# Expert 3 of the first mixture computed in split form, with two high halves of weights made by VectorE

**Profiler page.** The page is one execution under the profiler, slowest core; times in us unless marked ns, Lnnn a source line. Parts: engine busy times, 40 slices in busy tenths (PEclk is TensorE's granted clock), DMA queues, the critical chain, the costliest instruction groups (busy, mean ns, idle before and its releaser), DMA issues.

```text
span 102.5 us, 2096 instructions; the slowest of 8 cores (101.0 to 102.5 us)
## 1 busy us (share of the span) xinstructions
PE 94.1 (92%) x718; PEld 87.4 (85%) x718; DVE 74.7 (73%) x253; ACT 72.1 (70%) x155; POOL 13.9 (14%) x28
## 2 busy tenths in 40 slices
PE   5999976999999999999979999999999999898890
PEld 5977876999999998789847999999999979786680
DVE  4647497379977999927783899878898495754852
ACT  5663389998677992978685668877777555968650
POOL 1000000000800000039900000001565200000000
PEclk9999999999999999999999999999999999999999
DMA  2799999981330000000000000047000000000001
GB/s 75 163 309 259 337 366 278 308 331 36 88 67 2 6 0 0 0 6 0 0 0 0 0 3 0 3 96 269 0 0 3 6 0 0 0 0 6 0 0 51
DMA packets 2634, 7.87 MB, mean 77 GB/s; under 512 B 304, under 2 KB 832, under 8 KB 2496
## 3 DMA queue, kind: packets, MB, share of 16 engines
q1 hardware_dynamic: 2624, 7.73, 24.9%
HBM read 7.59 MB, written 0.15 MB: 75 GB/s over the span
## 4 chain that ended last, share of the span: by engine, by line
PE 56%; DVE 17%; DMA 11%; ACT 7%; issue 5%; SPq 3%; DVEq 0%
DMA w_raw<-w 11%; PE z L912 7%; PE z L915 6%; PE z L918 6%; PE y L983 3%; PE y L915 3%; PE y L912 3%; PE y L918 3%; DVE xh L531 2%; DVE w_lo L641 2%; PE SF L983 2%; PE y L996 2%; DVE stat L519 2%; DVE mv L523 1%; DVE x_res L653 1%
## 5 line engine op out<-in xcount | busy, mean ns | idle before, releaser
L403 ACT ACTIVATE h<-z,early_params 128x256 f32<-128x256 f32 x72 | 30.0, 474 | 7.4 <-PE z L918 7.1
L912 PE MATMUL z<-xT_hi,w_hi 128*128 128x256 f32 x72 | 21.5, 299 | 1.7 <-DVE w_lo L641 1.7
L918 PE MATMUL z<-xT_hi,w_lo 128*128 128x256 f32 x72 | 20.3, 282 | 0.2 <-DVE w_lo L641 0.2
L915 PE MATMUL z<-xT_lo,w_hi 128*128 128x256 f32 x72 | 20.2, 280 | 0.0
L629 DVE TENSOR_TENSOR h_lo<-h,h_hi 128x512 fp32r<-128x512 f32 x20 | 15.8, 791 | 3.0 <-ACT h_hi L412 1.4
L912 PEld LDWEIGHTS z<-xT_hi,w_hi 128*128 128x128 f32 x72 | 13.6, 189 | 2.6 <-DVE w_lo L641 2.1
L918 PEld LDWEIGHTS z<-xT_hi,w_lo 128*128 128x128 f32 x72 | 13.5, 188 | 0.4 <-DVE w_lo L641 0.4
L915 PEld LDWEIGHTS z<-xT_lo,w_hi 128*128 128x128 f32 x72 | 13.6, 189 | 0.1
L641 DVE TENSOR_TENSOR w_lo<-w_raw,w_hi 128x512 fp32r<-128x512 f32 x16 | 10.8, 684 | 3.5 <-ACT w_hi L417 3.4
L417 ACT ACTIVATE w_hi<-w_raw 128x512 fp32r<-128x512 f32 x15 | 9.7, 646 | 2.8 <-DMA w_raw<-w 2.8
L326 POOL TENSOR_TENSOR acc<-acc,weighted 128x256 f32<-128x256 f32 x6 | 5.3, 883 | 23.5 <-DVE weighted L691 23.3
(11 more groups left out here) (242 smaller groups left out, 200.6 us busy)
## 6 DMA issues: line engine op xcount, KB each, us to landing
w_raw<-w SPq DMA_DIRECT2D x8, 512.0 KB, 11.6
side_params<-side SPq DMA_DIRECT2D x1, 1221.0 KB, 18.6
w_bc<-w_rows SPq DMA_DIRECT2D x2, 384.0 KB, 5.3
w_raw<-w SPq DMA_DIRECT2D x2, 256.0 KB, 5.1
w_bc<-w_rows SPq DMA_DIRECT2D x1, 512.0 KB, 4.3
early_params<-early SPq DMA_DIRECT2D x1, 171.0 KB, 2.3
x_res<-x SPq DMA_DIRECT2D x1, 128.0 KB, 2.0
out<-x_res SPq DMA_DIRECT2D x2, 64.0 KB, 1.6
```

The source lines that it names most:

```text
L403: last = act.activation(h[n % H_BUFS][:, n2 * TOK:(n2 + 1) * TOK], z[n % Z_BANKS][:, n2 * TOK:(n2 + 1) * TOK], ACT.Silu, bias=bias1(q, i + ...
L912: pe.matmul(dst, hi, m_hi, start=start, stop=False)
L915: pe.matmul(dst, hi, m_lo, start=False, stop=False)
L918: return pe.matmul(dst, lo, m_hi, start=False, stop=stop)
```

**Old kernel.**

| what | before |
|---|---|
| time, median of 3 (range) | 105.61 us (104.25 to 106.17) |
| the profiled execution: time / span of its slowest core | 104.25 / 102.5 us |
| TensorE (PE) busy | 94.1 us, 92% |
| VectorE (DVE) busy | 74.7 us, 73% |
| ScalarE (ACT) busy | 72.1 us, 70% |
| share of the chain that ended last: PE / DVE / DMA / ACT | 56% / 17% / 11% / 7% |

**Reference program.**

```python
x = x + 0.5 * _L0_ffn_ref(_layernorm(x), ...)    # first mixture of experts
x = x + _L0_attn_ref(_layernorm(x), ...)         # state space block
x = x + 0.5 * _L0_ffn_ref(_layernorm(x), ...)    # second mixture, same weights
...
def _L0_ffn_ref(x, ...):                         # C = 128, I = 512, E = 8, K = 2
    logits = relu(xf @ Wr1 + br1) @ Wr2 + br2
    tg, ti = top_k(softmax(logits), K); tg = softmax(tg / K)
    out = silu(xf @ Ws1 + bs1) @ Ws2 + bs2       # shared expert
    for e in range(E):
        h = silu(xf @ We1[e] + be1[e]) @ We2[e] + be2[e]
        w = sum(tg * (ti == e), axis=-1)
        out = out + w[:, None] * h
```

**Patch.** Expert 3 joins the split ones in the first mixture. So VectorE splits `h` for pairs 6 and 7 (copy to fp32r, then subtraction), the second-layer products of expert 3 become split ones, its `combine_first` at pair 15 goes, and a `weigh_first` at pair 12 comes; since expert 3 is now the first to fill `acc`, expert 4's sum gets an addition too. The second-layer weights of expert 3, which were split at pair 16, are now split at pair 3, and the later ones move back; the last split of the list, at pair 17, is gone and one at pair 9 is new. The high halves of the second-layer weights of experts 4 and 5 are made by VectorE (at pairs 5 and 7) and no longer by ScalarE.

```diff
-SPLIT_EXPERTS_FIRST = (4, 5, 6)
+SPLIT_EXPERTS_FIRST = (3, 4, 5, 6)
...
-COMBINES_FIRST = ((10, 0), (12, 1), (14, 2), (15, 3), (17, 7))
-WEIGHTED_FIRST = ((14, 4), (15, 5), (16, 6))
+COMBINES_FIRST = ((10, 0), (12, 1), (14, 2), (17, 7))
+WEIGHTED_FIRST = ((12, 3), (14, 4), (15, 5), (16, 6))
...
-SPLITS = [(1, 0), (1, 1), (1, 2), (1, 3), (1, 4), (2, 4), (1, 5), (2, 5), (1, 6), (2, 6), (1, 7), (1, 8),
-          (2, 1), (2, 2), (2, 3), (2, 7)]
-SPLITS_AT = {j: k + 2 for k, j in enumerate((0, 1, 2, 3, 4, 5, 6, 7, 8, 10, 14, 15, 16, 17))}
+SPLITS = [(1, 0), (1, 1), (1, 2), (1, 3), (1, 4), (2, 3), (1, 5), (2, 4), (1, 6), (2, 5), (1, 7), (2, 6), (1, 8),
+          (2, 1), (2, 2), (2, 7)]
+SPLITS_AT = {j: k + 2 for k, j in enumerate((0, 1, 2, 3, 4, 5, 6, 7, 8, 9, 10, 14, 15, 16))}
+HIGH_ON_VECTOR = (1, SPLITS.index((2, 4)), SPLITS.index((2, 5)))
...
-            if 0 < k < FIRST_AT_PAIR:
-                eng.wait_ge(hi_split_v, k)
+            if k in HIGH_ON_VECTOR:
+                eng.wait_ge(hi_split_v, HIGH_ON_VECTOR.index(k) + 1)
...
-                    if f == 0 and j in SPLITS_AT:
+                    if f == 0 and j in SPLITS_AT and SPLITS_AT[j] not in HIGH_ON_VECTOR:
                         high_of(SPLITS_AT[j])
...
                     if f == 0 and j in SPLITS_AT:
+                        if SPLITS_AT[j] in HIGH_ON_VECTOR:
+                            high_of(SPLITS_AT[j])
                         low_of(SPLITS_AT[j])
```

More of the change, by code:

```diff
@@ L258, in wait_high @@
         def wait_high(eng, k):
-            if 0 < k < FIRST_AT_PAIR:
-                eng.wait_ge(hi_split_v, k)
+            if k in HIGH_ON_VECTOR:
+                eng.wait_ge(hi_split_v, HIGH_ON_VECTOR.index(k) + 1)
             else:
-                eng.wait_ge(hi_split, 1 if k == 0 else k + 2 - FIRST_AT_PAIR)
+                eng.wait_ge(hi_split, k + 1 - sum(v < k for v in HIGH_ON_VECTOR))
         def splits_before(f, j):
```

**Effect.** Run time went up by 2.4%.

The changed kernel took 108.3 us (median of 12 runs, 106.54 to 109.19) against 105.89 us (median of 12) for the kernel before: ratio 1.0238, 95% interval 1.0166 to 1.031, so about 2.5 us slower. The forecast was 107.4 us, with a range of 105.0 to 109.0. A median is taken over all runs, a ratio only over those that count as fast, in the main those within 1.5% of the fastest of their kernel.

The account below looks back on a forecast made before the run. TensorE and VectorE both full late in the first mixture, VectorE's order setting its end; 3.4 us added less 1.2 us of waits leaves about 2 us, a little less through overlap, for 107.4 us, range 105.0 to 109.0.

Parts of the forecast that it names:

- VectorE's program order: End of the first mixture, 33 to 40.6 us: VectorE's order sets it, busy 7.51 of 7.60 us; transposition waits for last accumulation.
- The added work: VectorE, nearly all between pair 5 and the last accumulation: splits, high halves, weighing, accumulation, less a combine; about 3.4 us net.
- The room: VectorE after pair 5: only two sizeable waits of 0.6 us, for TensorE to free split buffers, taking 1.2 us.
- The forecast's balance: VectorE in the first mixture: 3.4 us added less 1.2 us of waits, about 2 us left, slightly less through overlap.
- The relief at the end: End of the first mixture: the moved low half and vanished combine relieve VectorE only there; no separate size given.
- the lighter tail: VectorE, no low half at pair 17, no combine at 15; in the rival it keeps the last accumulation on time.
- TensorE's shorter pass: Expert 3's second layer on TensorE, shortened by some tenths of a microsecond.
- the forecast's rival: First mixture: VectorE's new work absorbed, TensorE's saving shows, 105.2 us; no own chance (0.57 within 2%, 0.05 over 2% faster).
- New waits of TensorE: TensorE, full until now, waits for `h_lo` from pair 8 on and ahead of the transposition; no separate size given.

**Why the prediction was right in direction and size, and which terms were off.**

The main cause: VectorE is full from pair 5 of the first mixture to the last accumulation, and the change puts more on it than it had time for. On core 1 the last accumulation began 16.15 us after the start of the copy of `wT` before the change and 18.53 us after it with the change, 2.38 us more, and the chain of work in that time names VectorE alone. That is the loss: the part behind the mixture took 62.0 us in both kernels. The forecast, 1.8 us above the 105.61 us that it started from, had the way right and fell somewhat short. The stretch spoken of below runs on VectorE from the copy of `wT` to the last sums into `x_res`; it was 18.6 us on every core before and 20.9 us after.

- **VectorE's program order sets the end of the mixture.** This was forecast from its 7.51 busy microseconds of 7.60, and it held. The kernel before, with expert 3 left plain and 2.8 us of idle copies and subtractions put on VectorE (the padded kernel below), had a stretch longer by 0.7 to 1.3 us on the cores with a granted clock of 1.00; TensorE, which had no wait there in the kernel before, then waited 0.7 us for `h_lo` on core 1. With the two high halves given back to ScalarE the changed kernel's stretch fell from 20.9 to 20.0 us, by the 0.9 us that the two copies take.
- **The added work, forecast at 3.4 us net: too low.** By the spacing of its instructions on core 1, VectorE got 4.1 us more ahead of the last accumulation: two splits 2.13, two high halves 0.89, one low half 0.60, a weighing 0.39, an accumulation 0.46 (0.11 of it because the weighing ahead of it then takes 0.51 and not 0.40 us to the next instruction), less a combine of 0.52, and 0.17 from a longer hold-up by GpSimd. The term that was missed is the low half. It was counted as neutral, since the number of low halves stays the same; but the one that left, at pair 17, stood behind the last accumulation, and the one that came, at pair 9, stands ahead of it.
- **The room, forecast at two waits of 0.6 us: too low as well.** 4.1 added and 2.4 lost make 1.7 us of room. The windows view says nearly the same: VectorE was busy for 17.00 of the 18.61 us before. Besides the two waits there was one of 0.22 us for ScalarE, and gaps too short for the list of waits. The padded kernel shows it too: 2.8 us put on it, 0.7 to 1.3 lost. The forecast's balance of 3.4 less 1.2, "about 2 us", came out at 2.4 partly by luck: both terms were too low, by 0.7 and 0.5 us, and the two misses nearly cancelled.
- **The relief at the end: next to none.** The forecast let the lighter tail help. The missing low half left VectorE idle for 0.42 us, waiting for the last expert's products; from the last accumulation the way goes through TensorE (transposition 0.44 us, then products), and the last sums began 2.37 us after that accumulation, against 2.46 before; the 0.09 us went again in the last sums themselves, 0.80 us against 0.71.
- **TensorE's shorter pass shows nowhere**, though the forecast's rival had it show in the time. On core 1 expert 3's second layer, with the bias products in its midst, took 2.25 us from its first product to the next first layer, 2.53 before: 0.28 us less. Over the stretch TensorE stood still for 1.85 us. Even with both high halves on ScalarE and GpSimd's products narrowed, the stretch was 18.78 to 18.82 us on the cores with a granted clock of 1.00, not below the 18.61 of before.
- **New waits of TensorE at pair 8 and ahead of the transposition** were forecast; they were 0.9 us at pair 8, 0.3 and 0.2 at two later pairs, and 0.5 us ahead of the transposition.

GpSimd has a part in the small room. Its products for the convolution weights held up one VectorE instruction by 1.1 to 1.3 us, on four of eight cores before and on all eight after (of the other four before, one lost 0.9 us, two lost 0.1 to 0.3 us twice, one nothing). Before, this cost nothing: core 1, with a hold-up to 1.81 us, and core 0, with none, both had a stretch of 18.6 us, as core 1 then waited 0.6 us for a split buffer and core 0 1.7. After, it counts nearly in full: with these products cut to 2 columns (the rest left out) the stretch fell by 1.17 us. So some of the 2.4 us is room that VectorE would have had without GpSimd's work at that time.

The whole-run ratios of the padded kernel, 1.0028 on one chip and 1.0333 on another, differ by the runs of before that they were taken against. On the first of the two chips two thirds of the cores in those runs had a mean granted clock below 0.995 and took 1.0 us longer by the median than the rest; on the other the ratio rests on only two of eleven runs of before. Over the cores at 0.995 or above the padded kernel's median span is 1.2 us longer than before on either chip, which agrees with its stretch.

**What to carry to other kernels.**

When TensorE is full and a second engine feeds it in program order, a saving on TensorE is worth nothing if that engine pays more than its waits hold. Sum the feeder's added and removed instructions only up to the point where its last result is needed: what leaves behind that point is no relief. And judge such a change by a stretch between two events of the same engine, on cores with the same granted clock in it; here it repeated within 0.2 us over the eight cores of the kernel before and of the changed one, where the times of whole runs scattered by over 2 us.

**What the runs showed of the hardware.**

A VectorE instruction can stand still while GpSimd works. Subtractions of two 128x512 tiles, 0.69 us alone, took 1.8 to 1.99 us beside GpSimd's three 128x128 products, which lasted 1.27 to 1.30 us together; a one-input copy to fp32r, 0.42 us alone, took 1.26 to 1.68 us in four traces. The subtractions' loss, 1.1 to 1.3 us, is that of all three products in a row, not of one. GpSimd loses as well: an earlier product of 128x64 took 0.83 us on one core and 0.30 on another. Core 7 of the kernel with the high halves on ScalarE, GpSimd:

```profile
25.37 0.83 POOL L332 TENSOR_TENSOR p_sq<-side_params 128x64 f32<-128x64 f32 x1 [24.41 <-DMA side_params<-side]
...
27.97 1.29 POOL L337 TENSOR_TENSOR conv_in<-side_params 128x128 f32<-128x128 f32 x3
```

The Trainium skill, page "SBUF — State Buffer", section "SBUF: two separate sides", gives a reason: VectorE and GpSimd share a pair of ports as an exclusive lock, which whoever starts first (a VectorE instruction in a mode that uses both its ports, or with two SBUF inputs against a GpSimd one that reads SBUF) keeps for the whole instruction. The trace agrees in that either engine is held up, with the numbers above. It does not bear out the order, as far as its starts tell: on all eight cores of the changed kernel the subtraction starts 0.08 to 0.14 us ahead of the three products and yet loses 1.2 to 1.3 us. Nor does it bear out the length: GpSimd's three products of 2 columns lasted 1.11 us on core 0, nearly as long as those of 128, and 1.83 or 1.84 us on six other cores, and the subtraction beside them on core 0 took 0.71 us. VectorE's loss here went with the columns that GpSimd worked on and not with the time that its instructions show as busy, though GpSimd's spans are rough; here the measurement decides.
